# Graph network on one core: the output stage's residual rows stored ahead, its normalisation on ScalarE, two buffers

**Trace summary.** The page is one execution under the profiler, slowest core; times in us unless marked ns, Lnnn a source line. Parts: engine busy times, 40 slices in busy tenths (PEclk is TensorE's granted clock), DMA queues, the critical chain, the costliest instruction groups (busy, mean ns, idle before and its releaser), DMA issues. The chain is left out here.

```text
span 1126.7 us, 23187 instructions
## 1 busy us (share of the span) xinstructions
PE 934.2 (83%) x5515; PEld 603.3 (54%) x5516; DVE 836.5 (74%) x2094; ACT 619.1 (55%) x1929; POOL 721.7 (64%) x859
## 2 busy tenths in 40 slices
PE   4666779529999999587399999999999999999863
PEld 1133323115455554376277767676767676777543
DVE  7875554317787777795288888888888888888657
ACT  3344444203233333275378787878787878787620
POOL 5777777757777777010477777777777777777500
PEclk9676899759999999899599999999999999999995
DMA  9645566647777777111878887888888788887302
GB/s 334 259 190 205 227 232 236 239 142 212 211 212 212 213 215 204 25 66 66 285 238 260 259 259 247 250 258 247 259 256 250 248 256 259 249 258 245 120 1 94
DMA packets 130322, 239.34 MB, mean 212 GB/s; under 512 B 58069, under 2 KB 70907, under 8 KB 130141
## 3 DMA queue, kind: packets, MB, share of 16 engines
q0 software_dynamic: 39840, 164.07, 45.1%
q1 hardware_dynamic: 90044, 74.39, 21.2%
q10 hardware_dynamic: 384, 0.28, 0.1%
HBM read 184.55 MB, written 54.12 MB: 212 GB/s over the span
## 5 line engine op out<-in xcount | busy, mean ns | idle before, releaser
L1250 POOL DMA_INDIRECT ring<-tab_d,ed x166 | 165.5, 997 | 67.3 <-issue 41.4
L888 PE MATMUL ps<-ring,aw 128*128 128x512 f32 x332 | 184.6, 644 | 22.3 <-DVE aw L836 13.6
L805 POOL DMA_INDIRECT ring<-xt_d,ed x166 | 158.9, 957 | 59.7 <-issue 39.6
L1299 PE MATMUL ps<-oh,mm_sb 128*128 128x128 f32 x1328 | 185.1, 283 | 4.5 <-DVE acc L1437 4.5
L483 POOL DMA_INDIRECT slots_d<-stage,stage_pos x157 | 156.4, 996 | 47.9 <-issue 45.7
L1299 PEld LDWEIGHTS ps<-oh,mm_sb 128*128 128x128 f32 x1328 | 167.4, 193 | 20.7 <-issue 13.7
L1353 ACT ACTIVATE ohs<-oh,ed 128x128 f32<-128x128 f32 x498 | 161.0, 386 | 0.0
L1364 ACT ACTIVATE dot<-ring,ed 128x128 f32<-128x128 f32 x498 | 153.6, 387 | 0.0
L1301 PE MATMUL ps<-ohs,mm_sb 128*128 128x384 f32 x332 | 135.0, 488 | 0.0
L1258 POOL TENSOR_TENSOR dot<-dot 128x256 f32<-128x256 f32 x83 | 60.7, 732 | 95.9 <-ACT dot L1364 95.9
L596 PE MATMUL ps<-wf,x 32*128 32x512 f32 x320 | 72.2, 826 | 51.1 <-ACT stage L525 36.8
(11 more groups left out here) (234 smaller groups left out, 1772.5 us busy)
## 6 DMA issues: line engine op xcount, KB each, us to landing
ef<-slots_d SPq DMA_DIRECT2D x83, 512.0 KB
ilb<-f_d SPq DMA_DIRECT2D x83, 128.0 KB
tab_d<-tabrow SPq DMA_DIRECT2D x5, 896.0 KB, 3.6
ed<-slots_d SPq DMA_DIRECT2D x166, 8.0 KB, 3.6
ring<-xt_d,ed POOLq DMA_INDIRECT x166, 3.8
ring<-tab_d,ed POOLq DMA_INDIRECT x166, 5.1
xt_d<-x SPq DMA_DIRECT2D x10, 257.0 KB, 3.4
out<-outrow SPq DMA_DIRECT2D x5, 512.0 KB, 2.8
```

What stands on the lines that cost most here:

```text
L805: gp.indirect_dma_start(xg[:, c, k, :], None, xt_d[:, :], bass.IndirectOffsetOnAxis(ap=ed[:, c, k, JD:JD + 1].bitcast(I32), axis=0))\
L888: pe.matmul(ps[:, 2 * u, :], aw[:, r, k, :], xg[:, c, k, 0:D], start=(alone or k == 0), stop=(alone or k == 1))
L1250: gp.indirect_dma_start(xj[:, r, k, :], None, tab_d[:, :], bass.IndirectOffsetOnAxis(ap=ed[:, c, k, JD:JD + 1].bitcast(I32), axis=0))\
L1299: pe.matmul(psA[:, P * m:P * m + P], mm_sb[:, u, k, P * m:P * m + P], oh[:, c % R, k, :], start=((alone or k == 0) and m == 0), stop=False)
```

**Timings so far.**

| what | value |
|---|---|
| time, median of 3 | 1128.84 us (1127.49 to 1133.95) |
| the profiled execution | 1128.39 us, span 1126.7 us |
| busy, TensorE / VectorE / ScalarE / GpSimd | 83% / 74% / 55% / 64% |
| node stage, about 466 to 530 us: VectorE busy from 490 to 502 us | 11.14 of 12.00 us |
| the same from 502 to 514 us | 11.13 of 12.00 us |
| output stage: first matmul to the end of the span | 1092.67 to 1126.7 us |
| output stage: first addition of PSUM on VectorE (L1497) | 1094.80 us |
| output stage: matmuls of a pair, first two pairs / last two | 2.02 and 2.05 us / 3.78 us |
| GpSimd, two operands, 128x256 (L1258) | 732 ns mean |
| GpSimd, tensor_scalar with a column operand, 128x128 (L1271) | 616 ns mean |

**Computes.**

```python
x = _layernorm(x + gnn0(x, edges))                 # x1, made in the node stage
# second layer (x is x1 = old_x)
...
out = segment_sum(edge_feat, edge_dst) + self_x    # acc, from the edge stage
out0 = out[:, :128] @ W_o0 + b_o0
out1 = einsum('nuc,uv->nvc', out1_in, W_o1)        # 128 channels x 3
x = _layernorm(x + merge(out0, out1) + old_x)      # x1 + (layer + x1) = 2*x1 + layer
```

**Modification.** In the node stage GpSimd stores `2*x1` in place of `x1`, in one `tensor_scalar`, waits for it, and adds the bias to the first 128 columns of each row; `x1_copied` now counts two per pair. In the output stage VectorE adds PSUM to the stored row directly; it computes the reciprocal and a shift, `-mean*rstd`, one pair later; ScalarE normalises as `scale*x + shift`. `hb`, the statistics, `outrow` and PSUM have two buffers. The five pairs are written out.

```diff
                     after(v, xtr_ready, q)
-                    after(v, x1_copied, q)
+                    after(v, x1_copied, q * 2)
...
                     gp.wait_ge(x1_ready, q + 1)
-                    gp.tensor_copy(x1[:, bass.ds(q * 2, 2), :], x1c[:, :, :]).then_inc(x1_copied, 1)
+                    gp.tensor_scalar(x1[:, bass.ds(q * 2, 2), :], x1c[:, :, :], 2.0, None, ALU.mult).then_inc(x1_copied, 1)
+                    gp.wait_ge(x1_copied, q * 2 + 1)
+                    gp.tensor_tensor(x1[:, bass.ds(q * 2, 2), 0:P], x1[:, bass.ds(q * 2, 2), 0:P],
+                                     bo_bc[:, :].unsqueeze(1).to_broadcast([P, 2, P]), ALU.add).then_inc(x1_copied, 1)
...
-                def residuals(q):
...
-                    v.scalar_tensor_tensor(hb[:, :, 0:P], x1[:, two, 0:P], 2.0, bo_bc[:, :].unsqueeze(1).to_broadcast([P, 2, P]),
-                                           ALU.mult, ALU.add)
-                    v.tensor_scalar(hb[:, :, P:D], x1[:, two, P:D], 2.0, None, ALU.mult).then_inc(ores_ready, 1)
...
                 def add_layer(q):
-                    v.wait_ge(ores_ready, q + 1)
+                    u = q % 2
                     v.wait_ge(ow_ready, q + 1)
-                    v.tensor_tensor(hb[:, :, 0:P], hb[:, :, 0:P], psO[:, :, 0:P], ALU.add)
+                    after(v, orow_ready, q - 1)
+                    v.tensor_tensor(hb[:, u, :, 0:P], x1[:, q * 2:q * 2 + 2, 0:P], psO[:, u, :, 0:P], ALU.add)
...
-                def norm(q):
+                def scales(q):
+                    u = q % 2
                     v.wait_ge(osd_ready, q + 1)
-                    v.reciprocal(rstd[:, :], sd_[:, :]).then_inc(orstd_ready, 1)
-                    v.wait_ge(orstd_ready, q + 1)
-                    after(v, out_done, q * 16)
-                    for k in range(2):
-                        ins = v.tensor_scalar(outrow[:, k, :], hb[:, k, :], mv[:, k, 0:1], rstd[:, k:k + 1], ALU.subtract, ALU.mult)
-                    ins.then_inc(orow_ready, 1)
-                pairs(v, (0, residuals), (0, add_layer), (0, norm))
+                    v.reciprocal(rstd[:, u, :], sd_[:, u, :]).then_inc(shift_ready, 1)
+                    v.wait_ge(shift_ready, q * 2 + 1)
+                    v.scalar_tensor_tensor(shift[:, u, :], mv[:, u, :, 0], -1.0, rstd[:, u, :], ALU.mult, ALU.mult).then_inc(shift_ready, 1)
+                written_pairs(v, (0, add_layer), (1, scales))
...
+                def norm(q):
+                    u = q % 2
+                    act.wait_ge(shift_ready, q * 2 + 2)
+                    after(act, out_done[u], q // 2 * 16)
+                    for k in range(2):
+                        ins = act.activation(outrow[:, u, k, :], hb[:, u, k, :], ACT.Identity,
+                                             bias=shift[:, u, k:k + 1], scale=rstd[:, u, k:k + 1])
+                    ins.then_inc(orow_ready, 1)
                 act.preload_act_table_set("sqrt_and_others")
-                pairs(act, (0, deviation))
+                written_pairs(act, (0, deviation), (1, norm))
...
                 def layer(q):
-                    after(pe, oh_done, q)
+                    after(pe, oh_done, q - 1)
```

More of the change, by code:

```diff
@@ L1465, in build @@
         sweep2.close()
[L1466 to L1471, removed]
+        hb = sb("hb2", [P, 2, 2, D])
+        stats = sb("stats2", [P, 2, 2, 6])
+        mv = sb("mv2", [P, 2, 2, 2])
+        sd_ = sb("sd2_", [P, 2, 2])
+        rstd = sb("rstd2", [P, 2, 2])
+        shift = sb("shift", [P, 2, 2])
+        outrow = sb("outrow", [P, 2, 2, D])
         ow_ready = sem("ow_ready")
-        ores_ready = sem("ores_ready")
         oh_done = sem("oh_done")
@@ L1477, in build @@
         osd_ready = sem("osd_ready")
-        orstd_ready = sem("orstd_ready")
+        shift_ready = sem("shift_ready")
         orow_ready = sem("orow_ready")
-        out_done = sem("out_done")
-        psO = ps[:, 0:2, :]
+        out_done = [sem(f"out_done{u}") for u in range(2)]
+        psO = ps[:, 0:4, :].rearrange("p (u k) n -> p u k n", u=2)
         with nc.Block() as block:
@@ L1485, in _ @@
             def _(v):
-                def residuals(q):
-                    two = bass.ds(q * 2, 2)
-                    after(v, orow_ready, q)
-                    v.scalar_tensor_tensor(hb[:, :, 0:P], x1[:, two, 0:P], 2.0, bo_bc[:, :].unsqueeze(1).to_broadcast([P, 2, P]),
-                                           ALU.mult, ALU.add)
-                    v.tensor_scalar(hb[:, :, P:D], x1[:, two, P:D], 2.0, None, ALU.mult).then_inc(ores_ready, 1)
                 def add_layer(q):
-                    v.wait_ge(ores_ready, q + 1)
+                    u = q % 2
                     v.wait_ge(ow_ready, q + 1)
-                    v.tensor_tensor(hb[:, :, 0:P], hb[:, :, 0:P], psO[:, :, 0:P], ALU.add)
+                    after(v, orow_ready, q - 1)
+                    v.tensor_tensor(hb[:, u, :, 0:P], x1[:, q * 2:q * 2 + 2, 0:P], psO[:, u, :, 0:P], ALU.add)
                     for k in range(2):
-                        rows = hb[:, k, P:D].rearrange("p (n m) -> p n m", m=3)
-                        ins = v.tensor_tensor(rows, rows, psO[:, k, P:D].rearrange("p (m n) -> p n m", m=3), ALU.add)
+                        ins = v.tensor_tensor(hb[:, u, k, P:D].rearrange("p (n m) -> p n m", m=3),
+                                              x1[:, q * 2 + k, P:D].rearrange("p (n m) -> p n m", m=3),
+                                              psO[:, u, k, P:D].rearrange("p (m n) -> p n m", m=3), ALU.add)
                     ins.then_inc(oh_done, 1)
@@ L1504, in add_layer @@
                     for k in range(2):
-                        ins = v.bn_stats(stats[:, k, :], hb[:, k, :])
+                        ins = v.bn_stats(stats[:, u, k, :], hb[:, u, k, :])
                     ins.then_inc(ostats_ready, 1)
@@ L1509, in add_layer @@
                     for k in range(2):
-                        ins = v.bn_aggr(mv[:, k, :], stats[:, k, :])
+                        ins = v.bn_aggr(mv[:, u, k, :], stats[:, u, k, :])
                     ins.then_inc(omv_ready, 1)
-                def norm(q):
+                def scales(q):
+                    u = q % 2
                     v.wait_ge(osd_ready, q + 1)
-                    v.reciprocal(rstd[:, :], sd_[:, :]).then_inc(orstd_ready, 1)
-                    v.wait_ge(orstd_ready, q + 1)
-                    after(v, out_done, q * 16)
-                    for k in range(2):
-                        ins = v.tensor_scalar(outrow[:, k, :], hb[:, k, :], mv[:, k, 0:1], rstd[:, k:k + 1], ALU.subtract, ALU.mult)
-                    ins.then_inc(orow_ready, 1)
-                pairs(v, (0, residuals), (0, add_layer), (0, norm))
+                    v.reciprocal(rstd[:, u, :], sd_[:, u, :]).then_inc(shift_ready, 1)
+                    v.wait_ge(shift_ready, q * 2 + 1)
+                    v.scalar_tensor_tensor(shift[:, u, :], mv[:, u, :, 0], -1.0, rstd[:, u, :], ALU.mult, ALU.mult).then_inc(shift_ready, 1)
+                written_pairs(v, (0, add_layer), (1, scales))
             @block.scalar
@@ L1525, in deviation @@
                 def deviation(q):
+                    u = q % 2
                     act.wait_ge(omv_ready, q + 1)
-                    act.activation(sd_[:, :], mv[:, :, 1], ACT.Sqrt, bias=epsc[:, 0:1]).then_inc(osd_ready, 1)
+                    act.activation(sd_[:, u, :], mv[:, u, :, 1], ACT.Sqrt, bias=epsc[:, 0:1]).then_inc(osd_ready, 1)
+                def norm(q):
+                    u = q % 2
+                    act.wait_ge(shift_ready, q * 2 + 2)
[4 more added lines that the diff above has]
+                    ins.then_inc(orow_ready, 1)
                 act.preload_act_table_set("sqrt_and_others")
-                pairs(act, (0, deviation))
+                written_pairs(act, (0, deviation), (1, norm))
             @block.tensor
@@ L1533, in layer @@
                 def layer(q):
-                    after(pe, oh_done, q)
+                    after(pe, oh_done, q - 1)
                     for k in range(2):
                         for c in range(4):
-                            mm = pe.matmul(psO[:, k, P * c:P * c + P],
+                            mm = pe.matmul(psO[:, q % 2, k, P * c:P * c + P],
                                            acc[:, q * 2 + k, P * c:P * c + P],
@@ L1547, in row_out @@
                     sp.wait_ge(orow_ready, q + 1)
-                    sp.dma_start(out[bass.ds(q * GE, GE), :].rearrange("(k p) w -> p k w", p=P), outrow[:, :, :]).then_inc(out_done, 16)
-                pairs(sp, (0, row_out))
-                sp.wait_ge(out_done, 16 * (NB // 2))
+                    sp.dma_start(out[bass.ds(q * GE, GE), :].rearrange("(k p) w -> p k w", p=P), outrow[:, q % 2, :, :]).then_inc(out_done[q % 2], 16)
+                written_pairs(sp, (0, row_out))
+                for u in range(2):
+                    sp.wait_ge(out_done[u], 16 * ((NB // 2 + 1 - u) // 2))
```

**After the run.** Run time went down by 0.58%.

| | before | after |
|---|---|---|
| median | 1131.47 us (7 runs, 1127.49 to 1133.95) | 1123.13 us (7 runs, 1122.0 to 1128.02) |
| ratio, 95% interval | | 0.9942 (0.9921 to 0.9963) |
| profiled execution | 1128.39 us, span 1126.7 us | 1126.26 us, span 1124.5 us |
| output stage, first matmul to the end of the span | 34.0 us | 30.0 us (1094.51 to 1124.5) |
| first to fifth addition of PSUM | 23.7 us | 18.3 us |

The kernel is faster by 0.58%. The interval, 0.37 to 0.79%, leaves open whether that is more than half a per cent. Runs of one kernel differ by more than the change is worth: 23 runs of the kernel before, taken with the experiments, have a median of 1129.69 us and lie between 1123.79 and 1133.28.

What follows compares the result with a forecast made beforehand. The prediction took VectorE to bound both the output and node stages. The output stage gains 4.3 us and the node stage loses 2.4, net about 2 us less: 1126.8 us, range 1122.5 to 1130.5.

Steps and rivals of the forecast that it cites:

- the addition of a pair would wait for the normalisation of the pair two before it: Output stage: from pair 2 on, ScalarE's normalisation is on the chain, because VectorE computes its shift just before that addition.
- The period: Output stage: about 3.35 + 0.2 + 1.2 + 0.2 = 4.95 us, three times; the first is 3.25.
- The sum for the output stage: Output stage: 4.3 us less, with the fifth addition 18.1 us after the first instead of 23.7, and a longer tail.
- ScalarE's normalisation: Output stage: 1,024 elements take 1.03 us as one instruction; as two, an estimated 1.2 us.
- VectorE's part: Output stage: 3.35 us stay from the addition to the reciprocal's end, and the shift adds about 0.2.
- TensorE would be no limit even at 3.78 us a pair: TensorE, with two PSUM buffers, runs ahead and is no limit even at its slower 3.78 us.
- The node stage's cost: Node stage: the addition holds up the second residual instruction by about 0.6 us in four of five pairs, 2.4 us more.
- the multiplication by a constant: Node stage: GpSimd's multiplication should cost what its copy does, 1.04 us.
- the addition behind it: Node stage: GpSimd's addition, some 0.7 us, comes on top and holds up the second residual instruction by about 0.6 us.
- the bound of the node stage: Node stage: VectorE bounds it, being busy 11.13 of 12 us.
- The slower end that the prediction named: Node stage: multiplication about 4.9 us a pair, residuals wait some 3.9 us in four pairs, 1140 us; slower over 0.5%: 0.06.
- which was given 0.16: Whole kernel: the chance of being faster by over 0.5%; within 0.5% had 0.78.

**Why the prediction was right in the output stage and wrong in the node stage.**

**Main cause.** The kernel became faster because the two residual instructions, 0.93 us a pair, left VectorE in the output stage, where VectorE had no longer gap than the 0.36 us a pair in which it waited for ScalarE's square root. With GpSimd's new store and without these two instructions, the normalisation left on VectorE with one buffer, the output stage took 30.6 us; the full change has 30.0 and the kernel before 34.0. So the rows make about 3.4 of the 4.0 us. TensorE's clock is not the cause, though it was lower in the trace before: at 1.2 GHz (0.50) the matmuls of each of the last two pairs took 3.78 us, and after the change 2.05 us at 2.4 GHz (1.00). Even before, they had ended 0.75 us ahead of the addition that needs them (1111.78 against 1112.53 us).

**The normalisation on ScalarE gives almost nothing, as forecast.** The prediction said that the addition of a pair would wait for the normalisation of the pair two before it, since two buffers and the late shift put that on the chain. The trace shows 1.66 us of idle VectorE before the third, fourth and fifth additions, ended by ScalarE. The period was put at 4.95 us and is 5.04 to 5.08; with VectorE normalising and the rows stored ahead it is 5.01 to 5.14. What is gained at the first pair (3.11 us to the second addition, as no buffer is awaited yet) is mostly given back at the end, where two normalisations follow each other and the last addition to the last row takes 6.38 us instead of 4.84. With a third buffer for the rows, the statistics and the scales the wait was gone: period 3.34 us, output stage 24.75 us.

**The sum for the output stage was right to 0.3 us:** 4.3 us forecast, 4.0 measured. ScalarE's normalisation was sized too small, 1.2 us from one instruction of 1,024 elements; as two instructions of 512 with operands per partition it takes 1.52. VectorE's part was sized slightly too large (3.55 us against 3.42). That TensorE would be no limit even at 3.78 us a pair was not tested, since its clock stayed at the higher level.

**The node stage's cost was wrong: 2.4 us forecast, none found.** With GpSimd's new store alone the kernel took 1129.85 us against 1129.69 for the kernel before, a ratio of 1.0008 (0.9988 to 1.0029). The interval alone does not exclude 2.4 us; the trace does, for the residual pair took 2.02 us and the pairs followed each other after 11.41 us, against 2.00 and 11.40 before. Three steps failed. First, the multiplication by a constant was said to cost what the copy costs, 1.04 us; it takes 2.77 us. Second, the addition behind it was said to hold up the second residual instruction by 0.6 us. The multiplication is so long that the addition begins when both are over (474.83 against 474.20 us), and it holds up only the first of them itself: the pair of instructions takes 2.0 us beside a copy of 1.04 us and beside a multiplication of 2.77 us, and 1.42 us beside no store. Third, VectorE was called the bound of the node stage because it is busy 11.13 of 12 us. When the store was left out and the residual became 0.6 us shorter, the pairs still followed each other after 11.39 us, and VectorE's wait for TensorE grew from 0.36 to 0.95 us. What sets the pace, as far as the waits show, is a chain of a table transfer, ScalarE and TensorE, on which the residual does not lie. A high busy share was read as a bound; the wait on TensorE's result in every period, which the timeline of before already had, spoke against it. The last pair shows it the other way round. There GpSimd's addition does meet a VectorE instruction, the squares (L1006); before the change and after:

```profile
519.65 0.96 DVE L1006 TENSOR_TENSOR sq<-ring 128x768 f32<-128x768 f32 x1
...
523.53 0.96 DVE L1031 COPY tabrow<-ps 128x768 f32<-128x768 f32 x1 [2.00 <-PE ps L1136]
```

```profile
520.43 1.44 DVE L1006 TENSOR_TENSOR sq<-ring 128x768 f32<-128x768 f32 x1
...
524.32 0.96 DVE L1031 COPY tabrow<-ps 128x768 f32<-128x768 f32 x1 [1.52 <-PE ps L1136]
```

VectorE's instruction is 0.48 us longer, its wait for TensorE (before L1031) 0.48 us shorter, and nothing comes later by it. The slower end that the prediction named, a multiplication of 4.9 us that VectorE waits out, did not come: 2.77 us, and a delay of 0.6 us as beside the copy.

**The total.** 1126.8 us was forecast, and 1123.13 measured, inside the range by 0.6 us, and by the medians beyond half a per cent below before, which was given 0.16. Striking the 2.4 us leaves 1124.5 us from the median first known. The medians differ by 6.6 to 8.3 us, depending on which runs of before are taken, and the output stage by 4.0 us. Beyond the 4.0 us, the interval of the ratio (4 to 9 us) leaves room for a part from other stages, but no trace shows one: in the one pair of profiled executions the stages ahead of the output stage were 1.8 us longer after the change, not shorter. Their length varies more than that from one execution to the next: the output stage began between 1091.33 and 1097.26 us in the profiled executions of five kernels (leaving out the one without a store, whose memset adds 4.2 us). The remainder stays open, as spread or otherwise, and that the total came out inside the range is in part luck.

**One difference not to be put down to the change.** In the profiled execution after, the second and third pairs of the node stage came 1.0 us later in all. TensorE's clock goes with it; columns are the stretch in us, its length, TensorE's busy us, the granted clock, and DMA. After, and then with the doubled rows alone (which has the same store), from 1.4 us earlier since its node stage began that much earlier:

```profile
472.00:476.00 4.00, 2.89 (x10) 0.50 0.00 0
476.00:480.00 4.00, 4.00 (x17) 0.50 0.00 0
```

```profile
470.60:474.60 4.00, 2.89 (x11) 0.50 0.00 0
474.60:478.60 4.00, 4.00 (x21) 0.74 0.00 0
```

Both begin at 1.2 GHz (0.50), after six microseconds of the node stage in which TensorE did nothing; the second kernel's clock rose to 2.4 GHz sooner, and its first two gaps between pairs are 9.73 and 11.77 us, as before the change (9.76 and 11.75), against 10.01 and 12.54. The store is not the reason: in the kernel with no store in the node stage the clock was 0.50 as long, up to 485.4 us, and the gaps were 10.01 and 12.43 us. With the store alone they were 10.01 and 12.18 us, with three buffers 10.01 and 12.84 us.

**What to carry to other kernels.**

Moving work to an idle engine pays only if the chain does not follow it there: ask which buffer the next step wants back, and at what point in the program's order its last reader can begin. Two buffers with a lag of one step still serialised here, as the scale was computed right before the step that reuses the buffer; a third buffer freed them, and computing the scale earlier may do so too, which was not run. And an engine that is busy nine tenths of a stage is not its bound while a short wait for the same engine ends every period: its work can grow by up to that wait at no cost, as the 0.48 us of the last pair did, and to shorten it gains nothing.

**What the runs showed of the hardware.**

GpSimd multiplies 128x1024 by a constant in 2.77 us, where it copies the same in 1.04 us, and adds 128x256 with two operands in 0.72 us. Per element, with the cost of the instruction as a whole in it, that is 2.7, 1.02 and 2.8 ns. The Trainium skill's "GPSIMD Engine Reference", section "Elementwise — side-by-side cycle accounting", gives 1.03 cycles per element for bodies of at most two operations and about 2.6 for a `tensor_tensor` of two inputs; at the 1.2 GHz that it reckons with, that is an estimate of 0.86 and 2.2 ns. It adds that today's software does not reach the rate of the hardware. The copy and the addition lie somewhat above these figures; the one-input multiplication lies at three times the first, and costs per element what the two-input addition does.

VectorE's two-input residual instruction is lengthened beside GpSimd's store, by about 0.6 us once (744 to 752 ns without a store, at most 1340 ns beside the copy and 1383 ns beside the multiplication), though the two stores differ by 1.7 us. Both residual instructions ended at 474.20 us in the trace after while the multiplication that had begun at 471.94 ran until 474.74. The Trainium skill's "SBUF — State Buffer", section "Who interferes with whom", says that VectorE with two SBUF inputs contends with a GpSimd instruction that reads SBUF; its section "SBUF: two separate sides" says that the first to start holds the ports for its whole instruction. The contention agrees with these rows. The whole-instruction hold is near the mark for the copy, of which 0.80 us were left when the residual began. It does not fit the multiplication, of which 2.58 us were left, and the measurement decides. What ends the hold after 0.6 us was not tried.

A delay that lasts as long as GpSimd's instruction does show in the run without a store in the node stage. Beside its memset of 128x5120, from 467.80 to 472.16 us, VectorE's instruction on 128x2 elements (L971) took 4.35 us instead of 0.17 and ended at 472.19 us.
